# Sliding-window softmax: masks added by bf16 products, minima per PSUM bank, exponentials from PSUM, and a hand-placed Gelu table load

## What was changed

Five things are changed, and the four `ORDER` strings (cut below) are replaced to fit. Scores: each of the 256 layer score products is preceded by a bf16 product, identity times mask, which opens the accumulation, so the mask is in the bank. Minimum: one VectorE reduction of a bank of 512 columns gives four minima, in place of four instructions that also wrote SBUF; a job is now one bank (one head of each pair) rather than half of both. Exponentials: ScalarE reads the scores from PSUM, and the next chunk's products wait for `exped` of both jobs in place of `maxed`. Queries: GpSimd multiplies queries and keys by their norms, 512 columns in place of 256. Gelu: the table load is an instruction of its own, behind the layer norm and ahead of the wait.

```diff
--- before.py
+++ after.py
@@ -42,6 +42,7 @@
 LN_SCALE = 2.0 ** 20
 QK_SCALE = 8.0
 BF16_UNSEEN = 0x7F62
+BF16_ONE = 0x3F80
 
 NU = 2 * NT
 UW = INNER
@@ -65,7 +66,7 @@
 
 def exps_done(i):
 
-    return NT * min(i, NC) + NW * max(i - NC, 0)
+    return NT * min(i, NC) + max(i - NC, 0)
 
 
 def norms_done(i):
@@ -85,18 +86,18 @@
...
@@ -124,7 +125,10 @@
     near = lambda back: unseen((back >= 0) & (back <= WINDOW))
     first = back[:P, :P]
     second = first + np.where(np.arange(P) < WINDOW, WINDOW, 0)[:, None]
-    masks = np.concatenate([np.zeros((P, P), np.uint16), unseen(first >= 0), near(first), near(second)], axis=1)
+    masks = np.concatenate([np.zeros((P, P), np.uint16), unseen(first >= 0), near(first), near(second),
+                            np.concatenate([near(first)[WINDOW:], near(first)[:WINDOW]], axis=0),
+                            np.concatenate([near(second)[WINDOW:], near(second)[:WINDOW]], axis=0),
+                            np.tile(np.eye(DH, dtype=np.uint16) * BF16_ONE, (2, 1))], axis=1)
 
     mean = np.full((P, P), 1.0 / P)
     centre = np.eye(P) - mean
@@ -164,8 +168,9 @@
             return [sb(f"{name}{s}", shape, dt) for s in range(NS)]
 
 
-        masks = sb("masks", [P, 2 * T], U16)
-        mask_causal, mask_local = masks[:, 0:T].bitcast(BF16), masks[:, T:].bitcast(BF16)
+        masks = sb("masks", [P, 3 * T + DH], U16)
+        mask_causal, mask_local, mask_swapped, ident16 = (
+            masks[:, of].bitcast(BF16) for of in (slice(0, T), slice(T, 2 * T), slice(2 * T, 3 * T), slice(3 * T, 3 * T + DH)))
         lnmats = sb("lnmats", [P, 2 * P + QG + NS])
         centre, mean = lnmats[:, 0:P], lnmats[:, P:2 * P]
         head_q = lnmats[:, 2 * P:2 * P + QG]
@@ -390,8 +395,8 @@
                     yield
                     pool.wait_ge(S["l_added"][s], k + 1)
                     pool.wait_ge(S["l_newton"][s], 3 * (2 * l + n // NT + 1))
-                    scaled = rot1[s][:, n, UW // 2:].rearrange("p (h d) -> p h d", d=DH)
-                    nc.gpsimd.tensor_tensor(scaled, scaled, rn[s][:, n, HL // 2:].rearrange("p (h b) -> p h b", b=1).broadcast_to(
+                    scaled = rot1[s][:, n, :].rearrange("p (h d) -> p h d", d=DH)
+                    nc.gpsimd.tensor_tensor(scaled, scaled, rn[s][:, n, :].rearrange("p (h b) -> p h b", b=1).broadcast_to(
                         scaled.shape), ALU.mult).then_inc(S["l_rawk"][s], 1)
                     yield
 
@@ -438,8 +443,11 @@
                     yield
                 for c in range(NH):
                     s, l, g = half_of(c)
+                    if c:
+                        pe.wait_ge(exped, exps_done(NC + 2 * c))
+                    else:
+                        pe.wait_ge(maxed, NC)
                     need("l_qkT", s, l * NU + (g + 1) * NT)
-                    pe.wait_ge(maxed, NC + 2 * c)
                     for p in range(2):
                         for t in range(NT):
                             cols = slice(p * T + t * P, p * T + (t + 1) * P)
@@ -447,9 +455,11 @@
                                 rows = slice(j * DH, (j + 1) * DH)
                                 for w in range(2):
                                     to = slice(w * WINDOW, (w + 1) * WINDOW)
+                                    seen = (mask_local if j == w else mask_swapped)[rows, t * P:(t + 1) * P]
+                                    mm(ps_s[to, j, cols], ident16[rows, :], seen, start=True, stop=False)
                                     q = qkT[s][rows, 0, 2 * g + p, t * P + w * WINDOW:t * P + (w + 1) * WINDOW]
                                     key = t * (1 + w) * WINDOW
-                                    last = mm(ps_s[to, j, cols], q, qkT[s][rows, 1, 2 * g + p, key:key + P], start=True, stop=True)
+                                    last = mm(ps_s[to, j, cols], q, qkT[s][rows, 1, 2 * g + p, key:key + P], start=False, stop=True)
                     last.then_inc(scored, 1)
                     yield
 
@@ -499,14 +509,13 @@
                     else:
                         pe.wait_ge(ctx_kept, NQ)
                     for p in range(2):
-                        pt, lo = probT[1][:, (NC + 2 * c + p) % NPT[1], :], p * T
-                        for tile, cols, of in ((0, slice(0, P), 0), (NT, slice(P, P + WINDOW), 2 * P),
-                                               (1, slice(P + WINDOW, T), 2 * P + WINDOW)):
+                        lo = p * T
+                        for tile, cols in ((0, slice(lo, lo + P)), (NT, slice(lo + P, lo + P + WINDOW)),
+                                           (1, slice(lo + P + WINDOW, lo + T))):
                             for j in range(2):
                                 v = (4 * g + 2 * p + j) * DH
-                                at_q = of + j * P
-                                last = mm(ps_v[j * DH:(j + 1) * DH, lo + cols.start:lo + cols.stop], vl[s][:, tile, v:v + DH],
-                                          pt[:, at_q:at_q + cols.stop - cols.start], start=True, stop=True)
+                                last = mm(ps_v[j * DH:(j + 1) * DH, cols], vl[s][:, tile, v:v + DH],
+                                          probT[1][:, (NC + 2 * c + j) % NPT[1], cols], start=True, stop=True)
                     last.then_inc(summed, 1)
                     yield
 
@@ -681,12 +690,14 @@
                           accum_out=sums[0][:, slot, t:t + 1]).then_inc(exped, 1)
                     yield
                 for i in range(NC, len(JOBS)):
-                    p, slot = prob[1][:, i % NR[1], :], i % NR[1]
+                    slot, j = i % NR[1], (i - NC) % 2
+                    if i >= NC + NR[1]:
+                        act.wait_ge(turned, i - NR[1] + 1)
                     act.wait_ge(maxed, i + 1)
                     for b in range(NW):
                         cols = slice(b * P, (b + 1) * P)
-                        A(p[:, cols], p[:, cols], ACT.Exp, scale=-1.0, bias=nmx[1][:, slot, b:b + 1],
-                          accum_out=sums[1][:, slot, b:b + 1]).then_inc(exped, 1)
+                        last = A(prob[1][:, slot, cols], ps_s[:, j, cols], ACT.Exp, scale=-1.0, bias=nmx[1][:, slot, b:b + 1], accum_out=sums[1][:, slot, b:b + 1])
+                    last.then_inc(exped, 1)
                     yield
 
             def keeps():
@@ -779,6 +790,8 @@
 
             def mlp(s, l):
                 yield from ln(s, 2 + l)
+                nc.scalar.preload_act_table_set("gelu_and_others")
+                yield
                 if not spread(s, l):
                     need("w1_ps", s, NHC * l + 2)
                 for c in range(NHC):
@@ -851,20 +864,10 @@
                     last.then_inc(maxed, 1)
                     yield
                 for i in range(NC, len(JOBS)):
-                    slot, c, p = i % NR[1], (i - NC) // 2, (i - NC) % 2
-                    s, l, g = half_of(c)
-                    dve.wait_ge(scored, NQ + c + 1)
-                    need("l_newton", s, 3 * (2 * l + g + 1))
-                    if i >= NC + NR[1]:
-                        dve.wait_ge(turned, i - NR[1] + 1)
-                    for t in range(NT):
-                        for j in range(2):
-                            b, h = 2 * t + j, 2 * p + j
-                            last = V_.tensor_tensor_reduce(
-                                out=prob[1][:, slot, b * P:(b + 1) * P], in0=ps_s[:, j, p * T + t * P:p * T + (t + 1) * P],
-                                in1=mask_local[:, t * P:(t + 1) * P], scale=rn[s][:, 2 * g + t, h:h + 1], scalar=3.4e38,
-                                op0=ALU.add, op1=ALU.min, accum_out=nmx[1][:, slot, b:b + 1])
-                    last.then_inc(maxed, 1)
+                    slot, j = i % NR[1], (i - NC) % 2
+                    dve.wait_ge(scored, NQ + (i - NC) // 2 + 1)
+                    V_.tensor_reduce(nmx[1][:, slot, :], ps_s[:, j, :].rearrange("q (b k) -> q b k", b=NW), AX_X, ALU.min
+                                     ).then_inc(maxed, 1)
                     yield
 
             def keeps():
```

More of the change, by code:

```diff
@@ L87 @@
     "pe": (
-        "aaaasaasatatatsbtbtvtbbtstbtbtstvtbtbtsvtaataatvtaaaatsatatstatatavtatatvtabbatatvtsatbbbavsbbbtbtbv"
-        "tbbtbavaaabbaabbbaasabbaaasatatatvtbbvabbabbaaabbsbaabbbsbbbtbbbbbtstbvbtstvaataavtabatbvabbababaabb"
-        "bbabb"),
+        "aaaasaaasatatstbttbtvtstbbtvtstbtbtvtstbtbtvtstaaataaataatsatatvtatatbbavtaabbtatvatabtsvaabbbtsbtbv"
+        "tbbaatbvbaabaabbbaasbabaaatsatatvtaavbbbbabbaaabbbbbbsbbaabstbbbtbbtsvtbbvtsataaavtatabvbabbababaabb"
+        "babbb"),
     "act": (
-        "aaaaaaeeeaeekeaeebebkeebbbbecbkeeeeeckeebeceekeceaeakeaeaeacakaeaeeceakaaacaeaecebbebbbbbbaabbbbaabb"
-        "eeaeaeaaaabbaaaabaabebbebebbbebbbbbebeeeaaababbb"),
+        "aaaaaaeeaeeekaeeebekebceebbbkeebeecekebeecebkeeceeekeeaaeekcaaeeacaaakaacaaecaeabebebbbbbbaabbbbaaae"
+        "bbeaeeaaaaabbaabababbebaeabbbbebebbbebbeeeaaaababbbb"),
     "dve": (
```

(8 more changed lines are left out.)

## The computation

```python
# per layer (DEPTH = 2), 8 heads of 64, WINDOW = 64, 256 tokens a sequence
q, k, v = split(shift_token(x) @ wqkv)
q = l2norm(q) * qs;  k = l2norm(k) * ksc
q, k = rotary_xpos(q, k)
# each window of 64 queries sees its own 64 keys and the 64 before
sim = einsum('bhwid,bhwjd->bhwij', q * 8.0, look_around(k))
sim = where((i < j) | (i > j + WINDOW) | (j == -1), -max, sim)
x = x + (softmax(sim) @ look_around(v)) @ wo
h = layernorm(shift_token(x)) * lg + lb
a, g = split(h @ w1 + b1)
x = x + (a * gelu(g)) @ w2 + b2
```

## Where the time went without the edit

| | before |
|---|---|
| median of 3 runs | 173.59 us (173.39 to 173.62) |
| profiled execution, span of its slowest core | 171.8 us |
| cores' spans | 170.6 to 171.8 us, granted clock 1.000 on all |
| PE busy | 154.2 us (90%) |
| PEld busy | 103.6 us (60%) |
| DVE busy | 129.8 us (76%) |
| ACT busy | 118.8 us (69%) |
| POOL busy | 76.1 us (44%) |
| chain by engine | PE 63%, DVE 21%, ACT 10%, issue 3%, POOL 1% |

### One profiled run, no edit

The page is one execution under the profiler, slowest core; times in us unless marked ns, Lnnn a source line. Parts: engine busy times, 40 slices in busy tenths (PEclk is TensorE's granted clock), DMA queues, the critical chain, the costliest instruction groups (busy, mean ns, idle before and its releaser), DMA issues.

```text
span 171.8 us, 3865 instructions; the slowest of 8 cores (170.6 to 171.8 us)
## 1 busy us (share of the span) xinstructions
PE 154.2 (90%) x1279; PEld 103.6 (60%) x1279; DVE 129.8 (76%) x497; ACT 118.8 (69%) x390; POOL 76.1 (44%) x98
## 2 busy tenths in 40 slices
PE   7998999999988999989788999988996579999993
PEld 5884565667643567755455765746752267867682
DVE  0368789973899985498997699967589968977553
ACT  2469899998466984956147997237699847653853
POOL 0003856694654798233227327551415766340000
DMA  5999910000000002000002000001100020000001
GB/s 96 241 351 324 310 47 0 4 0 0 2 4 0 4 17 48 0 6 0 0 0 61 4 0 0 4 0 30 35 4 0 0 61 4 0 0 6 0 0 61
DMA packets 3251, 7.39 MB, mean 43 GB/s; under 512 B 544, under 2 KB 1696, under 8 KB 3104
## 3 DMA queue, kind: packets, MB, share of 16 engines
q1 hardware_dynamic: 2800, 6.63, 13.3%
q10 hardware_dynamic: 432, 0.53, 1.2%
HBM read 5.84 MB, written 0.26 MB: 36 GB/s over the span
## 4 chain that ended last, share of the span: by engine, by line
PE 63%; DVE 21%; ACT 10%; issue 3%; POOL 1%; DVEq 0%; ACTq 0%
PE ps_t L468 9%; PE ps_d L604 7%; PE ps_d L587 7%; PE ps_v L488 7%; PE ps_d L647 4%; PE ps_v L413 4%; PE ps_s L436 4%; DVE rot L990 3%; DVE rot L273 3%; PE ps_d L630 3%; DVE probT L883 3%; PE ps_d L570 3%; DVE ss L959 3%; PE ps_s L452 3%; PE ps_d L517 2%
## 5 line engine op out<-in xcount | busy, mean ns | idle before, releaser
L374 POOL TENSOR_TENSOR prob_causal<-prob_causal,inv_causal 128x256 f32<-128x256 f32 (+1 forms) x32 | 25.7, 829 | 27.8 <-DVE inv_causal L890 27.8
L883 DVE COPY probT<-ps_t 128x384 f32<-128x384 f32 (+1 forms) x40 | 24.2, 604 | 8.4 <-PE ps_t L468 8.1
L680 ACT ACTIVATE prob_causal<-prob_causal,nmx_causal 128x128 f32<-128x128 f32 x64 | 28.3, 450 | 1.9 <-DVE nmx_causal L848 1.9
L380 POOL TENSOR_TENSOR prob_local<-prob_local,inv_local 128x512 f32<-128x512 f32 x16 | 16.7, 1041 | 27.7 <-DVE inv_local L894 27.7
L604 PE MATMUL ps_d<-w_qkv,hs 128*128 128x512 f32 x48 | 25.0, 616 | 4.0 <-DVE rot L273 3.7
L688 ACT ACTIVATE prob_local<-prob_local,nmx_local 128x128 f32<-128x128 f32 x64 | 24.8, 392 | 2.6 <-DVE nmx_local L863 2.6
L863 DVE CUSTOM_DVE_ANT_0 prob_local<-ps_s,masks,rn 128x128 f32<-128x128 f32 x64 | 18.4, 347 | 8.9 <-PE ps_s L452 8.9
L388 POOL TENSOR_TENSOR rot<-rot 128x512 f32<-128x512 f32 x16 | 20.4, 1272 | 3.8 <-DVE rot L273 3.6
L468 PEld LDWEIGHTS ps_t<-tables,prob_causal 128*128 128x128 f32 x96 | 10.3, 140 | 12.2 <-DVE probT L883 6.0
L468 PE MATMUL ps_t<-tables,prob_causal 128*128 128x128 f32 x96 | 16.9, 285 | 0.7 <-POOL prob_causal L374 0.5
L394 POOL TENSOR_TENSOR rot<-rot,rn 128x256 f32<-128x256 f32 x16 | 9.8, 614 | 17.4 <-DVE rn L977 16.9
(11 more groups left out here) (122 smaller groups left out, 329.3 us busy)
## 6 DMA issues: line engine op xcount, KB each, us to landing
w_qkv<-in_wqkv SPq DMA_DIRECT2D x1, 1536.0 KB, 12.9
vl<-vl SPq DMA_DIRECT2D x8, 128.0 KB, 2.3
w<-in_w SPq DMA_DIRECT2D x1, 768.0 KB, 14.9
w_v<-in_wv SPq DMA_DIRECT2D x1, 512.0 KB, 7.6
w_oa<-in_wo_a SPq DMA_DIRECT2D x1, 512.0 KB, 8.5
w_ol<-in_wo_l SPq DMA_DIRECT2D x1, 512.0 KB, 13.5
w<-in_w SPq DMA_DIRECT2D x1, 384.0 KB, 15.8
tables<-in_tables SPq DMA_DIRECT2D x1, 320.0 KB, 8.2
```

The source lines that it names most:

```text
L374: last = nc.gpsimd.tensor_tensor(p, p, inv[0][:, two, t:t + 1].broadcast_to(p.shape), ALU.mult)
L380: nc.gpsimd.tensor_tensor(p, p, inv[1][:, i % NR[1], :].rearrange("p (w b) -> p w b", b=1).broadcast_to(p.shape), ALU.mult).then_inc(norme ...
L680: A(p[:, cols], p[:, cols], ACT.Exp, scale=-1.0, bias=nmx[0][:, slot, t:t + 1], accum_out=sums[0][:, slot, t:t + 1]).then_inc(exped, 1)
L883: V_.tensor_copy(probT[m][:, i % NPT[m], :], ps_t[:, 0:n]).then_inc(kept, 1)
```

## On the chip

Change in run time: +4.4%.

| | before | after |
|---|---|---|
| median of 4 runs | 173.58 us (173.39 to 173.62) | 181.17 us |
| ratio, with its 95% interval | | 1.0439 (1.0424 to 1.0453) |
| profiled execution, span of its slowest core | 171.8 us (core 0) | 179.2 us (core 3) |
| core 0, clock 1.000 in both | 171.8 us | 176.9 us |

The forecast was 171.5 us, within 168.8 to 174.2. One of the four runs after took 192.36 us with the clock of one die at 0.88 to 0.90; it is left out of the ratio, and the median of the other three is 181.06 us.

The account below looks back on a forecast made before the run. No single engine was taken to bound the layers, but a chain hopping between PE, DVE, ACT and table loads. 173.6 - 2.6 - 2.5 + 2.0 + 0.7 + 0.5 = 171.7, say 171.5 us, between 168.8 and 174.2 us.

Parts of the forecast that it names:

- Exponentials from PSUM ... no more than 0.5 us more: Layers, a sequence's pair of chunks: score banks held until ScalarE is done open a ScalarE bubble, at most 0.5 us more.
- the chain's 1.54 us for eight exponentials: Layers' exponentials: the prediction read eight of them as 1.54 us of the chain before the change.
- Two Gelu table loads ... 2.6 us less: MLPs: two table loads of 1.28 us, issued before ScalarE's wait for the first product, should be hidden, 2.6 us less.
- VectorE ... 13 us lighter: Layer minima: 23.8 us of minima and reads become 10.8 us of reductions; counted as 2.5 us less.
- TensorE ... 2.0 us more: Layer scores: 256 added bf16 products, 5 to 9 us over eight chunks, two or three on the chain, 2.0 us more.
- GpSimd ... 0.7 us more: Query and key scaling: doubled columns, 0.6 us a unit over 16, one or two before the last transposes, 0.7 us more.
- The way to a slower kernel that the prediction named: Second layer: longer bank hold and doubled score products line up, four chunks add 1.5 us each, 177.0 us; slower's chance 0.18.

## Afterwards

### Why the prediction was wrong

The main cause: the change makes TensorE wait with a chunk's scores until ScalarE has done the exponentials of the chunk before, straight from PSUM, and it lays out the order of work anew around that. This order costs more than the new instructions save. The new order alone, with the old instructions, took 184.87 us against 173.52: 11.3 us. With TensorE's new wait, the hold of the score banks, added it took 187.26 us. The other new instructions give back 6.1 us of these 13.7, which leaves 7.6 us. On cores that kept the full clock the same sum is 8.8 + 1.2 - 4.1 = 5.9 us; most of the rest is a lower clock on the slowest core. That the hold is what makes the new order necessary is shown only in part, as said below.

In what follows a and b are a core's two sequences, and a chunk is four heads of one sequence in one layer, eight chunks in all.

- "Exponentials from PSUM ... no more than 0.5 us more" is the step that failed. It priced a short pause of ScalarE, in the old order. It also took the chain's 1.54 us for eight exponentials: that piece is four of them with their four reads, and the eight that TensorE must now wait for take 2.9 us in a row (153.14 to 156.04 us on core 0 after). In that order the second chunk of a pair starts 4.8 to 5.1 us behind the first, on TensorE in front of b's products. Held, it can't: with the new instructions and the old order put back up to the last layer, TensorE stood 2.23 us before the second chunk of b's first layer, its clock was 0.57 of full speed from 103 to 107 us, and the kernel took 182.91 us. In the last layer the old strings can't be kept as they are, by their letters: ScalarE has the exponentials that the second chunk would wait for behind squares of a product that TensorE issues behind that chunk's scores. In the new order two chunks of a pair start 6.6 to 7.5 us apart. Hold and new order together cost 10.0 us at full clock, and in the last layer, where the order already puts the scores behind the exponentials, the hold adds nothing (30.58 us against 30.60 from the end of b's first layer to the end of a's last window attention).
- No term of the sum priced the new ORDER strings, though the diff replaces all four. It was the largest term. Of its 11.3 us the last layer's part is 6.1 us (179.62 us with that part alone) and the part before it 5.3 us; at full clock they are 4.4 us each. Little of it is in the first, causal attention, where no instruction changed: a's comes 3.0 us later there, but by the end of b's only 0.4 us is lost. Part of the cost is a wait that the kernel before doesn't have: VectorE's copies behind the window attention end 0.15 us behind a GpSimd instruction, five of them with the order alone (0.66 to 1.16 us in place of 0.29) and three in the changed kernel (0.92 to 1.25 us). No run separates this part.
- The exponentials' share of the chain was not the cost. From 124 to 160 us they are 10.1 us of it in place of 1.54; with the last layer's first chunk put back ahead of b's products they were 5.9 us, and the kernel took 180.94 us against 181.17, a difference that the intervals don't separate.
- The clock was not in the sum. On cores 3 and 4 TensorE idled 1.9 us before the last layer's second chunk, and its granted clock was 0.60 from 136 to 140 us. From the end of b's first layer to the end of a's last window attention they took 29.86 us, where cores at full clock took 28.40. The kernel's time is that of the slowest core, so this is about 1.5 us of the 7.6. Fourteen warm-up products put there kept the clock at 1.000, and cost a core at full clock 1.05 us.
- "Two Gelu table loads ... 2.6 us less" was too much. The loads come ahead of the wait, but behind other work of ScalarE: the chain of core 0 after still has the first in front of the Gelus, as L793 and the 1.05 us of issue behind it (start us, us, what):

```profile
95.30 0.25 ACT L793
95.54 1.05 issue
96.59 1.20 ACT rot L800 x3
```

  From the end of the window attention to that of the MLP in layer 0 sequence a took 12.96 us against 12.55, and b 11.74 against 11.73, with 0.95 us more in each for a shifted copy that waited for GpSimd. If nothing else differs there, the loads gave 0.5 and 0.9 us in place of 1.28 each. Against the old instructions in the same new order (14.16 and 12.41 us) all new instructions gave 1.2 and 0.7 us there.
- "VectorE ... 13 us lighter", and 2.5 us less for it, rests on a sum that counts time twice. The 84 ns reads lie inside the minima, so the old group was 18.5 us of VectorE's time and not 23.8, and the relief is 8.0 us (18.5 to 10.5 us). In the same new order VectorE's busy time fell by 6.5 us, from 135.3 to 128.8 us on core 0. Against the kernel before, at 129.8 us, almost nothing is left, because the new order lengthens VectorE's instructions that work in SBUF alone by 4.5 us in sum, 3.0 of them in the copies that wait for GpSimd. What the reductions alone are worth in time was not measured. In the last layer the new order costs 5.4 us with the old instructions and 3.2 us with the new.
- "TensorE ... 2.0 us more" was too much. The mask products are 128 and not 256, since the trace has two records for each f32 score product. A chunk's scores grew from 1.10 to 1.32 us, and without the mask products the cores at full clock were 0.8 us faster, though the kernel was 0.5 us slower, with a lower clock on more cores. "GpSimd ... 0.7 us more" was not isolated. Its scaling stands on the last layer's chain (1.05 us at 146.93 us).
- The way to a slower kernel that the prediction named was that the hold and the score products' added work line up in the last layer, 1.5 us for each of four chunks, with VectorE's relief unused: 177.0 us. It had the direction and part of the place, as 3.2 us are lost in the last layer. It was not the mechanism: the wait itself costs nothing there, the added products 0.8 us in the whole kernel, and it had nothing for the order before the last layer or for the clock. That it lies nearer to 181.17 us than the forecast does is in part luck.

Open: whether some order under the held banks reaches 173.5 us, and how much of the new order the hold forces. Up to the last layer the old order can be kept, at 182.91 us; in the last layer it can't as it stands, but no run tried the smallest change that would make it run.

### What to carry to other kernels

When a buffer's release moves from an early consumer to a late one, compare the distance between two uses of that buffer before and after (here 4.8 us against 6.7 us) and ask what the engines that issue in order will stand behind; here the saved instructions were the smaller number. A hand-laid order is part of the diff like any instruction: give it a price, or at least a wide range, and look for stretches in which an engine used to do work inside its own waits. Before adding up the times of a group, look whether its instructions overlap: 18.4 + 5.4 us of minima and reads were 18.5 us of VectorE. Compare cores as well, and stretches between two instructions rather than start times, as the cores of one execution start up to 1.1 us apart here; a pause of 1.9 us cost some cores another 1.5 us by their clock.

### What the runs showed of the hardware

- A VectorE copy from SBUF to SBUF of 64x255 f32, 0.29 us alone, took 1.24 us beside a GpSimd addition and ended 0.15 us behind it, on all eight cores; a two-input form took 1.38 us in place of 0.42. An operation with one input in PSUM took its usual 0.42 us.
- Sixteen products in bf16 of 64x128, one in front of each f32 product of the same shape, lengthened a chunk's scores from 1.10 to 1.32 us, 14 ns each.
- An exponential of 128x128 from PSUM took 378 ns against 392 from SBUF, and in a row they came 0.342 us apart in place of 0.385.
- After 1.9 us with TensorE idle some cores had a granted clock of 0.60 over the next 4 us, and others, with the same pause, 1.000. It cost the former 1.46 us.
- A VectorE minimum of 128x128 that also writes its result took 347 ns, but four of them with their reads came 0.27 us apart.
